# Folding a norm's scale and offset into W1 on the chip, one norm between the stacks instead of two, and a new order of calls

## The diff under test

The norm of the FFN now gives only (x - mean) / std. The scale ln_g is multiplied into W1 on GpSimd after each load of W1 (12 times), and ln_b @ W1 is added to b1 once a layer, in the first stack, by products on TensorE and an addition on VectorE. Between the stacks one norm with the name rms takes the place of n1 and rms. The calls of all engines stand in a new order.

```diff
@@ NORMS
-        NORMS += [("n1", _n), ("rms", _n)]
+        NORMS.append(("rms", _n))
+SCALE_UNITS = [n for n in FFN_UNITS if n % TILES == 0]
+BIAS_UNITS = [n for n in SCALE_UNITS if n < LAYERS * TILES]
+LEAST_VAR = 1e-24 / D * 1e-5
...
@@ tensor
+            @for_units(BIAS_UNITS)
+            def ffn_bias(n):
+                f = ffn_unit(n)
+                pe.wait_ge(ffn_in[f // TILES % 2], 16 * (f // TILES // 2 + 1))
+                for half in range(2):
+                    for c, (lo, k) in enumerate(HCH):
+                        lo += half * HID
+                        last = pe.matmul(tp[1][0:k, half * NCH + c:half * NCH + c + 1], w_1(f)[:, lo:lo + k],
+                                         ln_b[:, ffn_layer(n):ffn_layer(n) + 1], start=True, stop=True,
+                                         skip_group_check=True)
+                last.then_inc(bias_filled, 1)
...
             for step in STEPS:
-                project_v(step - 1, 1)
+                values(step - 2, 1)
+                out_proj(step - 2, 0)
+                out_proj(step - 2, 1)
+                transpose_qk(step - 1, 0)
+                mid_centre(step - 2)
+                scores_mask(step - 1, 1)
+                mid_var(step - 2)
+                transpose_qk(step - 1, 1)
+                project_v(step - 1, 0)
+                scores_mask(step - 1, 0)
                 mid_spread(step - 2)
+                transpose_qk(step - 1, 2)
+                ffn_hidden(step - 2, 1)
                 scores(step - 1, 0)
-                ffn_hidden(step - 2, 1)
                 transpose_qk(step - 1, 3)
                 ffn_hidden(step - 2, 0)
-                scores_mask(step - 1, 1)
                 scores(step - 1, 1)
                 ffn_out(step - 2)
+                ffn_bias(step - 1)
+                project_v(step - 1, 1)
                 between_stacks(step - 2, 0)
...
-                values(step - 1, 1)
-                out_proj(step - 1, 0)
-                out_proj(step - 1, 1)
-                transpose_qk(step, 0)
-                transpose_qk(step, 1)
-                mid_centre(step - 1)
-                project_v(step, 0)
-                mid_var(step - 1)
-                scores_mask(step, 0)
-                transpose_qk(step, 2)
@@ scalar
             for step in STEPS:
-                between_stacks(step - 2, 0)
-                exps(step - 1, 1)
-                between_stacks(step - 2, 1)
+                take_v(step - 1, 1)
+                take_qk(step, 0)
                 take_squares(step, 0)
+                place_before(step - 1, 0)
                 take_squares(step, 1)
-                place_before(step - 1, 0)
...
                 set_mid(step - 1)
-                between_stacks(step - 2, 2)
+                mid_squares(step - 1)
+                take_qk(step, 3)
+                between_stacks(step - 2, 1)
                 drain_qk(step, 0)
-                mid_squares(step - 1)
                 drain_qk(step, 1)
+                take_v(step, 0)
                 drain_qk(step, 2)
-                take_v(step, 0)
-                take_v(step, 1)
                 gelu(step - 1, 0)
                 drain_qk(step, 3)
                 gelu(step - 1, 1)
                 gelu(step - 1, 2)
                 exps(step, 0)
                 set_next(step - 1)
+                between_stacks(step - 1, 0)
+                exps(step, 1)
@@ vector
             def ffn_scale(m):
-                dve.scalar_tensor_tensor(out=pv_spread, in0=cen[:, :], scalar=ln_g[:, l:l + 1], in1=pv_spread,
-                                         op0=ALU.mult, op1=ALU.mult).then_inc(xh_done, 1)
-            def ffn_offset(m):
-                dve.tensor_scalar(xn[:, :], pv_spread, ln_b[:, l:l + 1], None, ALU.add).then_inc(xn_done, 1)
+                dve.tensor_tensor(xn[:, :], cen[:, :], pv_spread, ALU.mult).then_inc(xn_done, 1)
+            @for_units(BIAS_UNITS)
+            def set_bias(n):
+                l = ffn_layer(n)
+                dve.wait_ge(bias_filled, l + 1)
...
+                for c, k in ((slice(0, NCH - 1), 128), (slice(NCH - 1, NCH), HCH[-1][1])):
+                    dve.tensor_tensor(b1_ln[0:k, l, :, c], b[0:k, :, c], by[0:k, :, c], ALU.add).then_inc(bias_set, 1)
...
                 scores_less_max(step - 1, 1)
+                weight_sums(step - 1, 0)
                 between_stacks(step - 2, 0)
+                set_bias(step - 1)
                 between_stacks(step - 2, 2)
-                between_stacks(step - 3, 7)
+                invert_sums(step - 1, 0)
                 between_stacks(step - 2, 1)
-                weight_sums(step - 1, 0)
                 between_stacks(step - 2, 3)
-                invert_sums(step - 1, 0)
                 weight_sums(step - 1, 1)
...
@@ gpsimd
+            @for_units(SCALE_UNITS)
+            def scale_w1(n):
+                f, l = ffn_unit(n), ffn_layer(n)
+                begin_wide()
+                pool.wait_ge(ffn_in[f // TILES % 2], 16 * (f // TILES // 2 + 1))
+                if n in BIAS_UNITS:
+                    pool.wait_ge(bias_filled, l + 1)
+                pool.tensor_tensor(w_1(f), w_1(f), ln_g[:, l:l + 1].to_broadcast([128, 2 * HID]),
+                                   ALU.mult).then_inc(w1_scaled, 1)
+                wide_end.append((w1_scaled, f // TILES + 1))
...
             for step in STEPS:
+                turn_add(step - 3, 3)
+                turn_norm(step - 3, 3)
+                scale_w1(step - 3)
                 normalise(step - 3, 0)
...
-                turn_add(step - 2, 3)
-                turn_norm(step - 2, 3)
```

More of the change, by code:

```diff
@@ L73 @@
 NORM_AT = {name: k for k, name in enumerate(NORMS)}
-CENTRED_AT = {name: k for k, name in enumerate(x for x in NORMS if x[0] != "rms")}
+LEAST_VAR = 1e-24 / D * 1e-5
 ROOT_BY = -256.0 / 3.0
@@ L188, in build @@
         xb_in = sb("xb_in", [128, T])
-        h_tile = sb("h_tile", [128, 128])
         sq = sb("sq", [128, 2 * INNER])
@@ L219, in build @@
         csq = sb("csq", [128, 128])
+        b1_ln = sb("b1_ln", [128, LAYERS, 2, NCH])
         rstd = sb("rstd", [128, 1])
@@ L278, in build @@
         clamped = sem("clamped")
-        rstd_steps, spread_done, xh_done, xn_done = (sem("rstd_steps"), sem("spread_done"), sem("xh_done"),
-                                                     sem("xn_done"))
+        rstd_steps, spread_done, xn_done = sem("rstd_steps"), sem("spread_done"), sem("xn_done")
+        bias_filled, bias_set, w1_scaled = sem("bias_filled"), sem("bias_set"), sem("w1_scaled")
         gate_filled, hid_filled = sem("gate_filled"), sem("hid_filled")
@@ L283, in build @@
         stack_done, x_stack, x_b, x_out = sem("stack_done"), sem("x_stack"), sem("x_b"), sem("x_out")
-        h_set = sem("h_set")
         both_filled, both_squared, both_kept = sem("both_filled"), sem("both_squared"), sem("both_kept")
@@ L438, in transpose_qk @@
                 wait(pe, tp_drained, TP * n + j - 1)
+                if j == 1 and n - 1 in BIAS_UNITS:
+                    pe.wait_ge(bias_set, 2 * (ffn_layer(n - 1) + 1))
                 for i in range(4):
@@ L528, in ffn_hidden @@
                 f = ffn_unit(m)
-                pe.wait_ge(ffn_in[f // TILES % 2], 16 * (f // TILES // 2 + 1))
+                pe.wait_ge(w1_scaled, f // TILES + 1)
                 pe.wait_ge(xn_done, f + 1)
@@ L599, in between_stacks @@
                         pe.wait_ge(x_stack, 2 * (t + 1))
-                        norm_centre(("n1", m), tile(xT, t))
+                        norm_centre(("rms", m), tile(xT, t))
                     elif i < 3:
-                        (norm_var, norm_spread)[i - 1](("n1", m))
-                    elif i < 5:
-                        (norm_var, norm_spread)[i - 3](("rms", m))
+                        (norm_var, norm_spread)[i - 1](("rms", m))
                     else:
@@ L626, in _ @@
                 between_stacks(step - 2, 2)
-                between_stacks(step - 2, 3)
-                between_stacks(step - 2, 4)
                 project_qk(step, 0)
@@ L631, in _ @@
                 project_qk(step, 2)
+                between_stacks(step - 2, 3)
                 values(step - 1, 0)
                 project_qk(step, 3)
-                between_stacks(step - 2, 5)
-                values(step - 1, 1)
-                out_proj(step - 1, 0)
-                out_proj(step - 1, 1)
-                transpose_qk(step, 0)
-                transpose_qk(step, 1)
-                mid_centre(step - 1)
-                project_v(step, 0)
-                mid_var(step - 1)
-                scores_mask(step, 0)
-                transpose_qk(step, 2)
         @block.scalar
@@ L648, in square_centred @@
             def square_centred(name):
-                act.wait_ge(cen_filled, CENTRED_AT[name] + 1)
+                act.wait_ge(cen_filled, NORM_AT[name] + 1)
                 act.activation(csq[:, :], mm_y, ACT.Square).then_inc(csq_done, 1)
@@ L737, in set_mid @@
                 if f:
```

(81 more changed lines are left out.)

## The program it belongs to

```python
def _layernorm(x): return (x - mean(x)) / sqrt(var(x) + 1e-5)

def rms_norm(x, gamma, size):
    return x / maximum(norm(x), 1e-12) * size ** 0.5 * gamma

def ffn_layer(x, g, bln, W1, b1, W2, b2):
    xn = (x - mu) / sqrt(var + 1e-05) * g + bln
    a, gate = split(xn @ W1 + b1, 2)
    return a * gelu(gate) @ W2 + b2

def L0_ffn(x):                       # a "stack": 6 layers, fp32, 16 heads of 64
    for i in range(6):
        x = attn_layer(shift_tokens(x), ...) + x   # q, k l2-normed, rotary, windows of 32
        x = ffn_layer(shift_tokens(x), ln_g[i], ln_b[i], W1[i], b1[i], W2[i], b2[i]) + x
    return x

x = x + L0_attn_a(_layernorm(x))     # linear attention
x = x + L0_ffn(_layernorm(x))        # first stack
x = x + L0_attn_b(_layernorm(x))     # starts with rms_norm(x, gamma); windows of 32, gates
x = x + L0_ffn(_layernorm(x))        # second stack, the same weights
```

## The kernel as it stood

| what | value |
|---|---|
| median of 3 runs | 642.97 us (642.13 to 643.0) |
| profiled execution | 641.99 us, span 640.1 us on its slowest core |
| spans of the 8 cores | 638.6 to 640.1 us |
| TensorE matmul busy | 530.2 us (83%) |
| VectorE busy | 480.6 us (75%) |
| ScalarE busy | 437.0 us (68%) |
| GpSimd busy | 369.2 us (58%) |
| chain that ended last | TensorE 54%, VectorE 24%, issue 10%, ScalarE 7%, GpSimd 3% |

### Profiler output for the unedited kernel

How to read it: one execution, slowest core, us unless ns; L and a number is a source line. 1 busy time by engine, 2 the same in 40 slices (tenths; PEclk the granted TensorE clock), 3 DMA queues, 4 the chain that set the end, 5 groups by cost and what they waited for, 6 DMA issues and landing times.

```text
span 640.1 us, 14283 instructions; the slowest of 8 cores (638.6 to 640.1 us)
## 1 busy us (share of the span) xinstructions
PE 530.2 (83%) x5020; PEld 361.2 (56%) x5020; DVE 480.6 (75%) x1275; ACT 437.0 (68%) x852; POOL 369.2 (58%) x471
## 2 busy tenths in 40 slices
PE   4677998898889888986968879888988898889865
PEld 3433675576556655754735536655755566557554
DVE  2366789889888888886252978888888888888952
ACT  1025777877787778774746557778777877787762
POOL 6245577558656865582030755865586568556830
PEclk9988999999999999997969889999999999999977
DMA  8600112022021120110201021120220211100000
GB/s 238 212 1 1 68 68 100 2 91 77 2 101 68 67 86 16 68 67 2 100 2 67 2 100 68 68 97 6 72 98 2 101 67 67 35 2 2 2 6 4
DMA packets 6118, 36.76 MB, mean 57 GB/s; under 512 B 672, under 2 KB 928, under 8 KB 2592
## 3 DMA queue, kind: packets, MB, share of 16 engines
q1 hardware_dynamic: 6048, 35.86, 16.3%
HBM read 35.73 MB, written 0.13 MB: 56 GB/s over the span
## 4 chain that ended last, share of the span: by engine, by line
PE 54%; DVE 24%; issue 10%; ACT 7%; POOL 3%; DMA 2%; DVEq 0%; POOLq 0%; ACTq 0%; SPq 0%
PE sc L467 8%; PE pj L415 7%; DVE turned L982 6%; PE mm L520 5%; PE tp L441 5%; DVE ssq L938 4%; PE pj L428 4%; PE mm L546 3%; PE mm L534 3%; PE pv L497 3%; PE pv L534 3%; DVE prT L1027 3%; PE sc L497 2%; DVE sums L1005 2%; PE mm L369 2%
## 5 line engine op out<-in xcount | busy, mean ns | idle before, releaser
L1211 POOL TENSOR_TENSOR pr<-pr,rs 128x512 f32<-128x512 f32 x52 | 54.1, 1043 | 205.4 <-DVE rs L1019 205.4
L415 PE MATMUL pj<-attn_w,x_in 128*128 128x512 f32 x192 | 107.2, 664 | 51.7 <-DVE turned L982 30.8
L1237 POOL TENSOR_TENSOR rot<-turned 128x512 f32<-128x512 f32 x96 | 121.2, 1273 | 22.0 <-DVE turned L982 18.9
L982 DVE TENSOR_TENSOR turned<-pj,tabs 128x1024 f32<-128x1024 f32 x96 | 116.4, 1213 | 4.2 <-ACT sq L678 3.9
L1246 POOL TENSOR_TENSOR rot<-rot,rn 128x512 f32<-128x512 f32 x96 | 99.1, 1043 | 9.5 <-DVE rn L838 7.7
L678 ACT ACTIVATE sq<-pj 128x512 f32<-128x512 f32 x96 | 57.3, 598 | 46.5 <-PE pj L415 43.4
L1224 POOL COPY dense<-prT 32x256 f32<-32x256 f32 x208 | 82.2, 395 | 10.0 <-DVE prT L1027 0.4
L415 PEld LDWEIGHTS pj<-attn_w,x_in 128*128 128x128 f32 x192 | 32.2, 198 | 95.3 <-DVE turned L982 56.5
L721 ACT ACTIVATE dense<-prT 32x256 f32<-32x256 f32 x156 | 64.8, 416 | 6.8 <-DVE prT L1027 4.7
L441 PE MATMUL tp<-early_sb,rot 128*128 128x128 f32 x416 | 62.7, 280 | 7.3 <-POOL rot L1246 5.9
L701 ACT ACTIVATE kT<-tp 64x512 f32<-64x512 f32 x104 | 61.4, 590 | 8.1 <-PE tp L441 6.9
(11 more groups left out here) (157 smaller groups left out, 970.3 us busy)
## 6 DMA issues: line engine op xcount, KB each, us to landing
attn_w<-attn_w SPq DMA_DIRECT2D x26, 1024.0 KB, 5.8
ffn_w<-ffn_w SPq DMA_DIRECT2D x12, 533.0 KB, 3.7
late_sb<-late SPq DMA_DIRECT2D x1, 1547.5 KB, 10.1
early_sb<-early SPq DMA_DIRECT2D x1, 321.0 KB, 3.5
out<-out_sb SPq DMA_DIRECT2D x2, 64.0 KB, 1.5
```

Of the source, the lines that this page charges most:

```text
L415: pe.matmul(pj[j % 2][:, :], x, w_qk(layer)[:, j * 512:(j + 1) * 512], start=True, stop=True).then_inc(pj_filled, 1)
L982: dve.tensor_tensor(turned[:, j, :, :].rearrange("p k (h c) -> p k h c", c=DH), by_head(pj[j % 2][:, :]).unsqueeze(1).to_broadcast([128, 2 ...
L1237: pool.tensor_tensor(dst, by_cos, by_sin[:, :, ::-1, :], ALU.add).then_inc(added, 1)
```

## Forecast, written ahead of the run

The prediction took a ring of waits through all four engines, none full, to bound each pass of about 21.8 us. Its terms, -7.4 + 9 + 7, gave a good 8 us; taking less of the last, it forecast 648 us, range 630 to 660.

## Measured

The edit cost 0.7% of the run time.

The changed kernel takes 646.98 us (646.9 to 647.57, 4 runs) against 642.6 us: ratio 1.007, 95% interval 1.0053 to 1.0088. It is slower by 4.4 us. The time is close to the 648 us forecast, but the way there was another, as the runs show.

The account below looks back on a forecast made before the run.

Parts of the forecast that it names:

- The second norm between the stacks: Between the stacks: the second norm, alone on the chain for 3.69 us on each of two tiles, disappears; about 7.4 us saved.
- The fold: Behind the FFN: bias products and W1's scaling delay the weights' normalising by about 1.6 us in six layers; 9 us lost.
- The order: Behind the FFN norm's spread: the third transpose and qT copy delay table load and exponentials 0.3 us; some 7 us over 24 units.
- the earlier squares: With the second half of v in TensorE's gap behind the FFN, they were to shorten each of 24 units by 0.6 us.
- its way to a faster kernel: Earlier squares and v's second half in TensorE's gap behind the FFN: 0.6 us less per unit, 630 us; faster given 0.33.

## Afterwards

### Why the prediction was right in its time and wrong in its steps

The changed kernel takes 646.98 us against 642.6 us before. The main cause is the wait of the write of x_in, the next layer's input, for the second half of v, which the new order put behind the FFN: ScalarE waited 12 times 0.9 us (10.9 us in all), and with two copies of x_in, which need no such wait, the same change takes 634.48 us, 12.5 us less and 7.8 us faster than the kernel before. Of the 12.5 us, 9.5 lie in the twenty steady passes (units 1 to 10 and 15 to 24, each from its first exponentials to those of the next unit), on every core alike; the rest lies in stretches where the cores of one kernel differ by 1 to 3 us among themselves. The bias products are second: without them, so with ln_b @ W1 left out, the changed kernel takes 641.35 us, 5.6 us less. The forecast was 648 us, within 630 to 660, and slower; its three terms were each wrong in size or place, and a gain of some 7 us was not in the sum. That the time still came within 1 us is luck: the errors cancelled.

- The second norm between the stacks was to save 7.4 us, as it stood alone on the chain for 3.69 us on each tile. With the norms made one in the old kernel, and nothing else, the time is 639.62 us against 642.25 us: 2.6 us saved. The step that failed was to take the length of a piece of the chain for the gain. The projections do start 3.5 us earlier. But ScalarE comes to copy them only after it has placed the other unit's weights, whose transposing moves by 1.0 us; on a core whose clock was back at 1.00 before the values, 2.9 us of the 3.5 were left at the copy to x_mid. On the slowest core the clock stayed at 0.50 up to the values and was 0.88 behind them, two projections took 2.07 instead of 1.12 us and the values 1.92 instead of 1.09 us, and 1.2 us were left. Why the clock came back on one core and not on the other stays open.
- The fold was to cost 9 us: twelve bias passes of about 1.4 us, a scaling of W1 of about 1.4 us, and the weights' normalising behind both, 1.6 us later in six layers (which would be nearly 10). The mechanism is in the trace: the passes take 1.25 us, the scaling 1.32 us, and the normalising starts 3.07 us after the exponentials instead of 1.69 us in the second stack, which has no bias products. The term was too large: it is 1.3 us in each of five layers, 7 us in the steady passes on every core, and 5.6 us in the time. With the scaling alone moved behind the rotary additions the kernel takes 646.06 us: the weights come 1.0 us earlier in the first stack, but half of that is lost to TensorE's later projections, and the new place costs 0.5 us in each layer of the second stack.
- The order was to cost 7 us, since the third transpose behind the norm's spread delays the copy to qT, the table load and the exponentials. This step failed in its place. The table load comes 4.94 us after the copy to x_mid (222.92 to 227.86) against 4.84 us before, and the exponentials 9.19 to 9.28 us after it in odd units (9.20 before) and, but for one, 9.37 us in even ones (9.62 before). Next to nothing was lost there. What the order lost is at x_in, and the prediction had listed the same call, the second half of v in TensorE's gap behind the FFN, as what might gain. It read the gap on TensorE and not the semaphore count in the call that writes x_in, which had been met without waiting as long as v came early.
- The prediction put the fold's shorter norm at nothing, as the scores had covered the hidden layer, and left the earlier squares out of its sum. That was a gain missed. Passes that hold neither of the two waits are shorter than before: 21.52 against 21.82 us in odd units with two copies of x_in, 20.91 against 21.30 us in the even units of the second stack. Over the twenty steady passes that is about 7 us, half of what the prediction named as its way to a faster kernel (0.6 us in each of 24 units). Which of the moved calls gives this, or the one instruction fewer in the norm, was not separated.

The account of the twenty steady passes, which take the same time on all cores of a kernel within 0.3 us (medians of the eight cores): 431.1 us before, 440.7 us changed, 431.2 us with two copies of x_in, 433.6 us without the bias products. So the wait of x_in costs 9.5 us there and the bias products 7.0 us; measured are +9.6 us, so the rest of the new order and the shorter norm give about -6.9 us by difference, as the passes without waits have it. Outside these passes the changed kernel is 4 to 5 us shorter (medians), of which 3.3 us lie between unit 11's exponentials and unit 15's, where the one norm is; so +4.4 us are left in the time.

The behaviour behind the main cause is that of queues in order. ScalarE's second exponentials, whose input VectorE had ready at 210.48, stood behind the write of x_in, before which ScalarE idled 0.91 us; the Trainium skill (PSUM — Partial Sum Buffer, Engine vs sequencer instructions) calls the queues of ScalarE, VectorE and GpSimd strictly first in, first out, and the trace agrees: 211.17 for the write, 211.95 for the exponentials.

### What to carry to other kernels

When a call is moved in a software pipeline, go through every wait that counts its semaphore, also those that have never waited: a guard for a buffer's reuse costs nothing until its reader moves behind the writer, and a second buffer may then be worth more than the move. Before a piece of the critical chain is booked as a gain, look for the next chain that ends at the same meeting point, and at the granted clock of the work behind it. When two kernels are compared by their slowest cores, look at the other cores as well: a stretch in which the cores of one execution differ by 2 us says little about the change. And place a once-a-layer task by what stands behind it in its engine's queue: the 1.32 us scaling cost nothing in the second stack and held the ring in the first, because there it waited for its input.

### What the runs showed of the hardware that was not expected

TensorE's clock took part in small changes, and it differed between cores of one execution that run the same program. In the changed kernel, in the eight us behind the gated attention's last transposing, the granted clock was 1.00 on five cores and 0.57 on the slowest, and the stretch to x_mid was 9.24 or 11.26 us long; the kernel with two copies of x_in had both kinds of cores too. With the norm between the stacks made shorter, the clock stayed at 0.50 during the projections behind it on two of the eight cores and stretched the values after them from 1.1 to 1.9 and 2.0 us; on the other six it was back at 1.00 by then.
